# Mirror fold of filter and weights, border tiles first, the single tiles' first product and a half-row copy to PSUM on ScalarE

**Profiler page.** How to read it: one execution, slowest core, us unless ns; L and a number is a source line. 1 busy time by engine, 2 the same in 40 slices (tenths; PEclk the granted TensorE clock), 3 DMA queues, 4 the chain that set the end, 5 groups by cost and what they waited for, 6 DMA issues and landing times. The chain is left out here.

```text
span 1208.8 us, 27618 instructions
## 1 busy us (share of the span) xinstructions
PE 1121.3 (93%) x6262; PEld 604.6 (50%) x6263; DVE 1075.6 (89%) x2463; ACT 565.1 (47%) x1415; POOL 818.1 (68%) x706
## 2 busy tenths in 40 slices
PE   5999998627999999999999999999999999999996
PEld 4555555313544455555555555555555555555553
DVE  7799999889886899899999989999999899999985
ACT  5556665454874443433443443443444344344332
POOL 1226656658873777677777777777777677777774
PEclk9999999858999999999999999999999999999998
DMA  8656756013555766666666666666666666666663
GB/s 330 239 191 223 236 159 183 18 41 91 173 172 153 166 174 171 162 174 171 168 176 167 169 168 175 170 169 174 172 165 176 169 169 174 171 166 172 174 165 105
DMA packets 219881, 203.81 MB, mean 169 GB/s; under 512 B 166239, under 2 KB 172815, under 8 KB 215746
## 3 DMA queue, kind: packets, MB, share of 16 engines
q1 hardware_dynamic: 184370, 124.31, 39.7%
q0 software_dynamic: 31248, 76.95, 21.5%
q10 hardware_dynamic: 4224, 2.10, 0.6%
HBM read 120.52 MB, written 45.02 MB: 137 GB/s over the span
## 5 line engine op out<-in xcount | busy, mean ns | idle before, releaser
L1417 PE MATMUL banks<-w_hi,arena 128*128 (+1 forms) x1076 | 409.0, 380 | 4.4 <-DMA arena<-arena 3.5
L1418 PE MATMUL banks<-w_lo,arena 128*128 (+1 forms) x1076 | 408.6, 380 | 0.0
L1419 PE MATMUL banks<-w_hi,arena 128*128 (+1 forms) x1076 | 408.6, 380 | 0.0
L703 ACT ACTIVATE arena<-xbuf,inf 128x512 f16<-128x512 f32 x141 | 101.8, 722 | 397.6 <-DVE xbuf L1218 397.6
L541 POOL DMA_INDIRECT xbuf<-in_L_attn_x,gidx x155 | 182.1, 1175 | 130.3 <-POOL xbuf L563 91.6
L543 POOL DMA_INDIRECT inf<-token_info,gidx x155 | 202.9, 1309 | 52.2 <-issue 51.2
L563 POOL TENSOR_TENSOR xbuf<-xbuf 128x512 f32<-128x512 f32 x128 | 162.7, 1271 | 34.3 <-DVE xbuf L1274 28.1
L519 POOL DMA_INDIRECT pair_tokens<-tok,slot x112 | 111.0, 991 | 101.6 <-DVE slot L1070 69.6
L547 POOL DMA_INDIRECT out<-xbuf,sidx x128 | 143.7, 1122 | 41.3 <-issue 40.7
L1417 PEld LDWEIGHTS banks<-w_hi,arena 128*128 128x128 f16 x1076 | 105.3, 98 | 127.6 <-issue 14.9
L1419 PEld LDWEIGHTS banks<-w_hi,arena 128*128 128x128 f16 x1076 | 105.5, 98 | 123.6 <-issue 0.8
(11 more groups left out here) (299 smaller groups left out, 1812.8 us busy)
## 6 DMA issues: line engine op xcount, KB each, us to landing
xbuf<-in_L_attn_x SPq DMA_DIRECT2D x32, 1024.0 KB, 5.8
arena<-extra_sums SPq DMA_DIRECT2D x128, 256.0 KB, 2.7
arena<-in_L_ffn_expert_weights SPq DMA_DIRECT2D x8, 1024.0 KB, 9.2
extra_sums<-arena SPq DMA_DIRECT2D x28, 256.0 KB, 2.3
xbuf<-in_L_attn_x,gidx POOLq DMA_INDIRECT x155
inf<-token_info,gidx POOLq DMA_INDIRECT x155
token_info<-info ACTq DMA_DIRECT2D x8, 256.0 KB, 5.6
arena<-arena SPq DMA_TRANSPOSE x128
```

The source lines that it names most:

```text
L703: nc.scalar.activation(hi4[ring(i, k)], uv2[:, b], ACT.Copy, scale=inf2[:, k, 1:2]).then_inc(hi_ready, 1)
L1417: mm(ps, hi[:, c], wh, start=(c == 0), stop=False)
L1418: mm(ps, hi[:, c], wl, start=False, stop=False)
L1419: end = mm(ps, lo[:, c], wh, start=False, stop=(c == C - 1))
```

**Timings so far.**

| what | value |
|---|---|
| median of three runs | 1213.31 us |
| the profiled execution's own time, its span | 1210.61 us, 1208.8 us |
| TensorE matmul busy | 1121.3 us, 93% of the span |
| VectorE busy | 1075.6 us, 89% |
| GpSimd busy | 818.1 us, 68% |
| ScalarE busy | 565.1 us, 47% |
| VectorE L1248, sum added to the first product (128x512), x128 | 95.9 us, mean 749 ns |
| VectorE L1214, first fold (128x256, both sources in SBUF), x155 | 141.9 us, mean 915 ns |
| VectorE L928, L935 (low parts of the weights, 128x1024) | 1.28 us each |
| GpSimd L541, L543, L547 (indirect DMA), L563 (addition, 128x512), means | 1175, 1309, 1122, 1271 ns |

**Computes.**

```python
# x: (16, 1024, 512), i.e. 16384 tokens of 512
xn = layernorm(x)                                   # over the last axis
D = fractal_dimension(xn); filt = wave_filter(D, 512)
x1 = ifft(fft(xn) * filt).real                      # a circulant 512x512 product
bits = (sigmoid(x1 @ W_el + b_el) > 0.5)            # 24 bits, Golay-corrected
s = x1 + golay_correct(bits) @ W_le + b_le
logits = xn @ router_w.T                            # 8 experts
probs = softmax(logits); the two best experts a, b of each token, weights w
g = silu(sum over the two of (xn @ expert_weights[e] + probs[e]) * w[e])
out = x + s * g
```

**Modification.**

- The fold pairs column j with column H-1-j at the second level (a mirror) for both sums and differences, so all four filter chunks meet 128 columns. The first-level fold writes `sides`, the second reads one half in reversed order. The unfolding is likewise mirrored and works on 128x256 pieces. The rows of the expert weights are reordered on the host to suit, and the weights' fold has two more half-size operations per expert.
- Tiles that are shared by two pairs are put first; the last 100 of the 128 main tiles are "single": no stored sum is loaded or added, and ScalarE makes the first product's copy instead of VectorE.
- For all but the first main tiles ScalarE copies the first half of the row of tile m+3 to PSUM bank 0 in its step m, ahead of the indices, and VectorE's first fold takes that half from there.
- The low parts of four experts' weights are made by TensorE (float32 product minus high part) and ScalarE copies.

```diff
@@ main_rounds
-            with eng.Fori(XR + 1, MR - 1) as i:
+            with eng.Fori(XR + 1, 2 * XR) as i:
                 for k in range(U):
                     step(i, k)
+            with eng.Fori(2 * XR, MR - 1) as i:
+                for k in range(U):
+                    step(i, k, single=True)
@@ ScalarE
+            def low(n):
+                e = EXPERT_ORDER[n]
+                for c in range(C):
+                    act.wait_ge(low_mm, C * n + c + 1)
+                    nc.scalar.activation(w_lo[:, e, c], psum[:, LOW_BANKS[c]], ACT.Copy).then_inc(low_out, 1)
...
+            def half_copy(i, k):
+                n = i * U + k
+                act.wait_ge(ld_x2[k], landed(i, k))
+                act.wait_ge(uv_ready, n - 1)
+                nc.scalar.activation(psum[:, 0, k % 2 * H:(k % 2 + 1) * H], x2[:, k, 0:H], ACT.Copy).then_inc(half_in, 1)
...
-            def step(i, k, last=False):
+            def step(i, k, last=False, single=False):
                 m, b = (i - XR) * U + k, k % 2
+                if single:
+                    act.wait_ge(coef_picked, 2 * m + 1)
+                    act.wait_ge(z_ready, m - 1)
+                    act.wait_ge(e_done, 2 * m + 1)
+                    nc.scalar.activation(t2[:, b], psum[:, 4 + b], ACT.Copy, scale=cab[:, k, 0:1]).then_inc(t_ready, 1)
...
-                nc.scalar.activation(ysb2[:, b, Q:E], psum[:, 2 + b, Q:E], ACT.Copy, scale=1.0 / (XS * CS)).then_inc(y_copied, 1)
+                nc.scalar.activation(ysb2[:, b, 0:H], psum[:, 2 + b, H:E], ACT.Copy, scale=1.0 / (XS * CS)).then_inc(y_copied, 1)
...
                 nc.scalar.activation(g2[:, b], z2[:, b], ACT.Silu, bias=inf2[:, k, 2:3]).then_inc(g_ready, 1)
+                if not (last and k + 3 >= U):
+                    half_copy(*at(i, k, 3))
                 if not (last and k + 2 >= U):
                     bits_part(*at(i, k, 2))
                     main_coef(*at(i, k, 2))
@@ VectorE, halves_of
-                V.tensor_tensor(raw2[:, b, 0:H], x2[:, k, 0:H], x2[:, k, H:E], ALU.add).then_inc(raw_ready, 1)
-                V.tensor_tensor(uv2[:, b, H:E], x2[:, k, 0:H], x2[:, k, H:E], ALU.subtract)
+                after(dve, uv_ready, n)
+                if extra(i) or (first_main(i) and k < 2):
+                    first_half = x2[:, k, 0:H]
+                else:
+                    dve.wait_ge(half_in, (i - XR) * U + k - 1)
+                    first_half = psum[:, 0, k % 2 * H:(k % 2 + 1) * H]
+                V.scalar_tensor_tensor(sides[:, 0], first_half, inf2[:, k, 0:1], x2[:, k, H:E], ALU.subtract, ALU.add)
+                V.tensor_tensor(sides[:, 1], first_half, x2[:, k, H:E], ALU.subtract).then_inc(raw_ready, 1)
                 dve.wait_ge(raw_ready, n + 1)
-                V.scalar_tensor_tensor(uv2[:, b, 0:Q], raw2[:, b, 0:Q], inf2[:, k, 0:1], raw2[:, b, Q:H], ALU.subtract, ALU.add)
-                V.tensor_tensor(uv2[:, b, Q:H], raw2[:, b, 0:Q], raw2[:, b, Q:H], ALU.subtract).then_inc(uv_ready, 1)
+                left, right = sides[:, :, 0:Q], sides[:, :, H - 1:Q - 1:-1]
+                V.tensor_tensor(uv2[:, b, 0:H].rearrange("p (s q) -> p s q", s=2), left, right, ALU.add)
+                V.tensor_tensor(uv2[:, b, H:E].rearrange("p (s q) -> p s q", s=2), left, right, ALU.subtract).then_inc(uv_ready, 1)
@@ VectorE, step
-                dve.wait_ge(ld_e[k], 16 * (i - XR + 1))
                 dve.wait_ge(coef_picked, 2 * m + 2)
-                dve.wait_ge(e_done, 2 * m + 1)
-                V.scalar_tensor_tensor(t2[:, b], psum[:, 4 + b], cab[:, k, 0:1], ebuf[:, k], ALU.mult,
-                                       ALU.add).then_inc(t_ready, 1)
+                if not single:
+                    dve.wait_ge(ld_e[k], 16 * (i - XR + 1))
+                    dve.wait_ge(e_done, 2 * m + 1)
+                    V.scalar_tensor_tensor(t2[:, b], psum[:, 4 + b], cab[:, k, 0:1], ebuf[:, k], ALU.mult,
+                                           ALU.add).then_inc(t_ready, 1)
...
-                for part, sign in enumerate((ALU.add, ALU.subtract)):
-                    ins = V.scalar_tensor_tensor(yp2[:, b, part * Q:(part + 1) * Q], psum[:, 2 + b, 0:Q], 1.0 / (XS * CS),
-                                                 ysb2[:, b, Q:H], ALU.mult, sign)
-                ins.then_inc(yp_ready, 1)
+                even, odd = psum[:, 2 + b, 0:H].rearrange("p (s q) -> p s q", s=2), ysb2[:, b, 0:H].rearrange("p (s q) -> p s q", s=2)
+                V.scalar_tensor_tensor(folded[:, :, 0:Q], even, 1.0 / (XS * CS), odd, ALU.mult, ALU.add)
+                V.scalar_tensor_tensor(folded[:, :, H - 1:Q - 1:-1], even, 1.0 / (XS * CS), odd, ALU.mult,
+                                       ALU.subtract).then_inc(yp_ready, 1)
@@ TensorE, step
-                    if c < 2:
-                        ys, fh, fl = yb[:, c * Q:(c + 1) * Q], cq_hi[:, c], cq_lo[:, c]
-                    else:
-                        ys, fh, fl = yb[:, H:E], c_hi[:, c - 2], c_lo[:, c - 2]
+                    ys, fh, fl = yb[:, c * Q:(c + 1) * Q], cq_hi[:, c], cq_lo[:, c]
```

More of the change, by code:

```diff
@@ L98, in build @@
     LOW_AT = {1: 4, 2: 5, 3: 6, 12: 7}
+    ON_PE = 4
+    LOW_BANKS = (1, 3, 4, 2)
     FIRST_TOKEN = (R - 1) * P * TB - 1
@@ L133, in build @@
         cst = sb("cst", [P, C * H + 2 * C + len(BLOCKS) + CW])
[L134 to L137, removed]
+        cq_hi = sb("cq_hi", [P, C, Q], F16)
+        cq_lo = sb("cq_lo", [P, C, Q], F16)
         wle3 = sb("wle3", [96, E], BF16)
@@ L141, in build @@
         ident_h = sb("ident_h", [P, P], F16)
+        minus_h = sb("minus_h", [P, P], F16)
         wcat = sb("wcat", [P, C, P])
@@ L183, in build @@
         tslot = sb("tslot", [P, 1])
+        spots = sb("spots", [P, 6])
         tend = sb("tend", [P, 1])
@@ L234, in build @@
         wlm = scr[0:96, 7168:7168 + E // 2].bitcast(BF16)
-        cqf = scr[:, 7680:7680 + H].rearrange("p (s q) -> p s q", s=2)
+        cqf = scr[:, 7680:7680 + E].rearrange("p (s q) -> p s q", s=C)
         xb = xbuf[:, :, :, :].rearrange("p u t e -> p (u t e)")
@@ L259, in build @@
         raw2, uv2, o2, ysb2, s2, sg2 = (two(xb, U * E + 2 * E * i) for i in range(6))
-        yp2 = raw2[:, :, H:E]
+        sides, folded = (raw2[:, i].rearrange("p (s h) -> p s h", s=2) for i in range(2))
         z2, g2 = (two(arena, 2 * E * i) for i in range(2))
@@ L274, in build @@
         acc2 = two(arena, 17 * E + 4 * HB)
+        scaled_at = [20 * E + P * i for i in range(ON_PE)]
+        scaled = [arena[:, a:a + P] for a in scaled_at]
         in_tile, in_lane = (arena[:, 16 * E + i * TB * P // 2:16 * E + (i + 1) * TB * P // 2].bitcast(F16).rearrange(
@@ L318, in build @@
         wdiff_ready, wadd_ready = sems("wdiff_ready wadd_ready")
+        scaled_ready, low_mm, low_out = sems("scaled_ready low_mm low_out")
         rows_ready, rows_loaded, rows_float, exps_mm, toks_mm, slots_found, tiles_ready = sems(
@@ L335, in build @@
         yp_ready = sem("yp_ready")
+        half_in = sem("half_in")
         TURN = (0, 1, 3, 5)
@@ L362, in main_rounds @@
                 step(XR, k)
-            with eng.Fori(XR + 1, MR - 1) as i:
+            with eng.Fori(XR + 1, 2 * XR) as i:
                 for k in range(U):
                     step(i, k)
+            with eng.Fori(2 * XR, MR - 1) as i:
+                for k in range(U):
+                    step(i, k, single=True)
             for k in range(U):
-                step(MR - 1, k, last=True)
+                step(MR - 1, k, last=True, single=True)
         def first_main(i):
@@ L492, in _ @@
             G.tensor_copy(ident_b[:, :], ident[:, :])
+            G.tensor_scalar(minus_h[:, :], ident[:, :], -1.0, None, ALU.mult)
             G.tensor_copy(ident_h[:, :], ident[:, :]).then_inc(ident_ready, 1)
@@ L504, in halves @@
                 pool.wait_ge(ld_w[e % LH], 16 * (e // LH + 1))
-                G.tensor_tensor(diff[:, DIFF_AT[e]], w[:, 0:CH], w[:, CH:C], ALU.subtract).then_inc(wdiff_ready, 1)
-                pool.wait_ge(wdiff_ready, 1)
[L507 to L511, removed]
+                d = diff[:, DIFF_AT[e]]
+                G.tensor_tensor(d, w[:, 0::2], w[:, 1::2], ALU.add).then_inc(wadd_ready, 1)
+                pool.wait_ge(norm_ready, e + 1)
+                G.tensor_tensor(w[:, 1::2], w[:, 0::2], w[:, 1::2], ALU.subtract).then_inc(wdiff_ready, 1)
+                pool.wait_ge(wadd_ready, 1)
+                G.tensor_tensor(quart[:, e, 0], d[:, 0], d[:, 1], ALU.add)
+                G.tensor_tensor(quart[:, e, 1], d[:, 0], d[:, 1], ALU.subtract).then_inc(wadd_ready, 1)
+                pool.wait_ge(wdiff_ready, 1)
+                pool.wait_ge(wadd_ready, 2)
+                G.tensor_tensor(d[:, 0], w[:, 1], w[:, 3], ALU.add)
+                G.tensor_tensor(d[:, 1], w[:, 1], w[:, 3], ALU.subtract).then_inc(pool_halves, 1)
             def scatter(i, buf):
@@ L524, in _ @@
             pool.wait_ge(far_stored, 16 * FILLS)
-            for i in range(R - 1):
+            for i in range(R - 2):
```

(109 more changed lines are left out.)

22 lines of the change are left out of this document (7 added, 15 removed).

**Effect.** Slower: a run takes 11.3% more time than it did.

The changed kernel takes 1351.95 us (median of 8 runs, 1348.41 to 1356.09) against 1213.83 us before, measured beside it: a ratio of 1.113 (95% interval 1.1109 to 1.1151). It is 11% slower, 138 us, where 1200 us was predicted.

The account below looks back on a forecast made before the run. It took GpSimd's own work (6.27 us a tile) to bound the main stage, single tiles at 6.2 us. Minus 19, plus 5, minus 3, plus 3 gave about 14 us saved: 1200 us, 8 in 10 between 1178 and 1238.

Parts of the forecast that it names:

- TensorE sets the pace: Main stage: TensorE needs 6.39 us a tile, hardly idling; all-narrow filter chunks save 0.31 us a tile, 40 us over 128 tiles.
- GpSimd, running without waits, needs 6.27 us a tile: Main stage: GpSimd's own work, 37.63 us for six tiles, is barely reduced by the change, so savings stay below TensorE's.
- the way to the other side: ScalarE's half-row copy ahead of the index writes closes a loop with GpSimd's gathers; slower by over 0.5% had chance 0.25.
- The ring would be about 6.9 us: Two gathers, landing, copy and about 1.2 us of small ScalarE work; with landing always 2.65 us, kernel about 1260 us.
- Part of the stretch of VectorE's first fold will move to the second fold.: VectorE's first fold, 915 ns mean against 0.42 us alone, loses about 0.5 us of stretch, part moving to the second.
- VectorE ends near 5.8 us a tile: Main stage, single tiles: VectorE, busy about 6.2 us a tile before, falls to near 5.8 us and stops being the limit.
- The first stage pays some 5 us for the longer weight fold: First stage: about 1 us per expert on VectorE; four experts' low parts net 3 us gain; extra tiles' folds cost 2 to 4.
- In the 28 double tiles nothing changes: Main stage, 28 double tiles: VectorE stays near 6.4 us a tile, so nothing is saved there.
- Single tiles come to 6.2 us.: Main stage, 100 single tiles: 6.2 us each, 0.19 us less a tile, 19 us saved.
- the forecast's floor: Main stage: GpSimd's own work without waits, 6.27 us a tile, or up to 0.4 us quicker index work when less disturbed.

**Why the prediction was wrong.**

The main cause of the 138 us is the place of ScalarE's half-row copy, not the copy. In its step m ScalarE waited for the rows of tile m+3, which GpSimd had gathered one step earlier, and only then wrote the index that GpSimd needs for its next gather. That made a ring of one tile: gathers, landing, copy, index, next gather, 7.35 us in the profile, and a tile cannot be faster than its ring. With the same copy moved behind the index writes the kernel took 1208.1 us instead of 1352.0; with the wait left at its place and nothing copied, 1325.4 us; without copy and wait, 1258.8 us; and the kernel before with only this copy added went from 1216.1 to 1383.7 us. The last one shows that neither the new folding nor ScalarE's first product is needed for the loss. Of the 143 us between the two profiled executions 129 lie in the main stage, where the ring runs (7.43 us a tile against 6.42); 14 us lie before it, where VectorE has a longer fold of the weights to do.

Point by point:

- "TensorE sets the pace, 6.39 us a tile, and the narrow filter saves 0.31 us." Right in size: the filter fell from 0.99 to 0.67 us. In the kernel as changed it bought nothing, since TensorE then waited 147 us for transposed rows.
- "GpSimd, running without waits, needs 6.27 us a tile, so single tiles come to 6.2." This is the step that failed. It took each engine's own work as the bound and left the ring out of the sum, although the same text had described it as the way to the other side. What set the tile was the ring, 7.35 us in the tile taken apart and 7.43 on average. The sum should have compared 6.4 with the ring first.
- "The ring would be about 6.9 us if landing always took 2.65 us, and the kernel 1260 us." The mechanism was right, its terms were mis-sized. In the tile taken apart landing took 1.63 us, not 2.65, and the two gathers 2.33. But the copy and the small ScalarE instructions took 2.49 us instead of the 1.6 that 0.4 for the copy and 1.2 for the rest make, because the two coefficient picks now stand idle 0.67 and 0.46 us before they start (0.00 and 0.27 in a tile of the trace before). The restart of GpSimd after the index took 0.90 us and was not counted at all, though the gather rows of the main stage before show an idle 0.87 us ahead of them, as this one of GpSimd's timeline does:

```profile
748.11 1.13 POOL L541 DMA_INDIRECT xbuf<-in_L_attn_x,gidx  x1 [0.87 <-POOL xbuf L563]
```

With that 0.87 us the forecast's 6.9 would have been 7.8 us, and still 6.8 with the short landing: in both cases above the pace of 6.39 us, so that the ring was no side case with a chance of 0.25. The longer idle time of the picks could not be read from the kernel before.
- "Part of the stretch of VectorE's first fold will move to the second fold." It did not. With the copy behind the indices the first fold from PSUM took 0.48 us inside GpSimd's addition, never more than 0.486 in 126 tiles, while without the copy, from SBUF, it took up to 1.57 us. The instruction with two SBUF sources was held up beside the addition and the one with a PSUM source was not. The Trainium skill, "SBUF — State Buffer", section "Who interferes with whom", says that VectorE with at most one SBUF input outside the two-port modes does not contend with GpSimd. By that rule the traces agree, 0.48 us against up to 1.57. The two instructions of the second fold stayed at 0.43 and 0.42 us on average (from 620 to 1150 us), with both sources in SBUF: in one tile of that kernel they start at 905.29 and 905.63 us, where GpSimd's addition ends at 905.33. The well-placed copy is worth 50.7 us against no copy at all.
- "VectorE ends near 5.8 us a tile, no longer the limit." It was not the limit, and lower still: with the copy behind the indices it was busy 435.4 us for 85 tiles from 620 to 1150 us, 5.1 us a tile. The same count gives 5.8 us for the kernel before (483.5 us, 83 tiles), where the forecast started from 6.2.
- "The first stage pays some 5 us for the longer weight fold, the low parts give back 3, the extra tiles' folds cost 3." Mis-sized, 5 us in all against 14.0: the two added half-size operations cost 0.83 us each for seven experts, 11.7 us, and a rank wait grew by 2.1 us; the first output was scattered 14.0 us later. VectorE was busy in 227.7 of the first 250 us before, which left little room to hide them; that they are the whole of it is argued from this sum, not shown by a run. The gathers began 15.3 us later (at 280.4 us instead of 265.1), so the stage of the extra tiles gave back only 1.3 us.
- "In the 28 double tiles nothing changes" (double: those that still load a stored sum). With the copy behind the indices that holds: 6.51 us each (additions at 396.55 and 578.84 us) against 6.49 in the kernel before (383.87 and 565.48 us). With the change as made they took 7.91.
- "Single tiles come to 6.2 us." With the copy behind the indices the first 16 of them took 6.28 us (to 679.32 us), and GpSimd's gathers were released by its own addition, as the forecast's floor has it. The main stage saves 16.8 us there and the work before it costs 12.6 more, by the first and last scatters of both traces: 4.2 us, like the two spans (1208.8 and 1204.5 us). The medians are 8.0 us apart (1216.1 and 1208.1 us).

What stays open: why the coefficient picks stand idle longer behind a late wait. Over a whole run they stood idle 43.8 us in the kernel before, 46.2 us in the changed kernel without the copy and 50.8 us with the copy behind the indices, but 127.9 us in the changed kernel, 147.1 us with the wait alone and 126.3 us in the kernel before with the copy added. So the longer idle time comes with the wait ahead of the picks; the profile puts it down to "issue", and no run takes it apart. Open too is what the mirrored folds and ScalarE's first product are worth each: no run has one of them alone.

**What to carry to other kernels.**

When an instruction with a new wait is put into an engine's program, write down what that engine releases after it, and follow the release back to the wait: if it comes round, the ring's length divided by the number of tiles it spans is a floor under the tile time, whatever the engines' busy shares say. Compare that floor with the present pace before adding up savings, and count in it the landing and the restart of the gathering engine, which here were 1.6 and 0.9 us. An in-order engine that feeds addresses to a DMA should write them before it waits for that DMA's data: here the same copy, a few instructions later, turned 11% slower into half a per cent faster.

**What the runs showed of the hardware.**

- An indirect gather's row on GpSimd ends long before its data are there: in the changed kernel the row of the token information's gather (16 KB) had a median of 1.01 us, and from its start to the landing it was 2.5 to 3.0 us, median 2.6; for the gathers of 256 KB the median to landing was 3.4 us. The Trainium skill says so too, in "Perfetto Trace Analysis", section "DMA Instruction — SWDGE (GPSIMD)": the profiler's end is when the last descriptor has been generated, not when the data have moved. The trace agrees: in one tile of the changed kernel the row ended at 904.46 us and the copy that waited for the data started at 906.09 us. The Trainium skill's page "DMA: Bandwidth & Descriptors", section "Anatomy of one DMA — SWDGE (gpsimd) path", gives 2.0 us plus bytes over 436 GB/s, which as an estimate is 2.04 and 2.6 us for these two sizes; the measured 2.6 and 3.4 us are longer, and they decide.
- In the changed kernel 0.90 us passed from the end of ScalarE's index write to the start of GpSimd's gather, and in the kernel before 0.87 us where the gather followed GpSimd's own addition. Between two gathers back to back it was 0.30 us.
- The granted clock doesn't explain the loss: from 620 to 1150 us TensorE was granted 0.99 of full speed on average in the changed kernel and 1.00 with the copy moved, the level of 2.4 GHz in both. From 400 to 620 us it was 0.96 in the changed kernel, where TensorE was busy in 179.9 of 220 us, and 1.00 in the kernel before, where it was busy in 219.0; the ring has no instruction of TensorE in it.
